# GpSimd drains its transfers in each pass of the slot loop of a routed expert layer, and once behind it

### What is the reference?

```python
c = cond(x, ...)                       # layer norms, side MLPs, one MLP over 6 parts
logits = einsum('bth,eh->bte', c, router_w) + router_b
topv, topi = top_k(logits, 2); gates = softmax(topv)
for e in range(8):                     # gate_w, up_w: 1024x256, down_w: 256x1024
    w = sum(gates * (topi == e), -1)
    h = silu(c @ gate_w[e].T) * (c @ up_w[e].T)
    acc += (h @ down_w[e].T) * w
out = x + acc
```

### What was edited?

In each pass of the loop GpSimd raises a semaphore that nobody waits for (`pool_held`) and executes `drain()`, behind the copy of the next indices and in front of the wait for `xt_done` and the gather. The test `not isinstance(s, int)` leaves out the three gathers ahead of the loop. Behind the loop the same pair stands once, in front of the last two scatters.

```diff
                 pool.wait_ge(next_copied, s - (EARLY - 1))
+                if not isinstance(s, int):
+                    pool.sem_inc(pool_held, 1)
+                    pool.drain()
                 pool.wait_ge(xt_done, s)
                 pool.sem_inc(pool_held, 1)
                 pool.indirect_dma_start(rows_of[:, 0, :], None, c_dram,
...
                 gather_slot(s + 3)
                 scatter(s)
                 gathered(s + 3)
+            pool.sem_inc(pool_held, 1)
+            pool.drain()
             for i in range(2):
                 pool.wait_ge(y_ready, ahead + (i + 2))
```

### Where does the old version spend its time?

How to read it: one execution, slowest core, us unless ns; L and a number is a source line. 1 busy time by engine, 2 the same in 40 slices (tenths; PEclk the granted TensorE clock), 3 DMA queues, 4 the chain that set the end, 5 groups by cost and what they waited for, 6 DMA issues and landing times.

```text
span 459.5 us, 15544 instructions
## 1 busy us (share of the span) xinstructions
PE 409.0 (89%) x5084; PEld 370.7 (81%) x5085; DVE 302.9 (66%) x775; ACT 256.1 (56%) x564; POOL 265.8 (58%) x338
## 2 busy tenths in 40 slices
PE   2788899999999986878999999998999999999990
PEld 2256687777779885778999999998999998999990
DVE  2688888888868975454666766765766666444440
ACT  1733455555865535455766766665767665454540
POOL 5866755555466054537567667665666677556451
PEclk9999999999999999898999999999999999999995
DMA  7999262110432405432454355255155222221221
GB/s 193 357 287 397 75 223 90 46 46 16 168 120 112 146 13 157 86 113 53 143 171 117 89 160 161 46 164 168 35 160 164 42 31 37 27 33 31 34 30 15
DMA packets 21248, 52.35 MB, mean 114 GB/s; under 512 B 6038, under 2 KB 14614, under 8 KB 19132
## 3 DMA queue, kind: packets, MB, share of 16 engines
q1 hardware_dynamic: 12028, 38.56, 25.0%
q0 software_dynamic: 9200, 13.53, 15.0%
HBM read 45.32 MB, written 8.98 MB: 118 GB/s over the span
## 4 chain that ended last, share of the span: by engine, by line
PE 52%; issue 13%; DVE 12%; DMA 9%; POOL 8%; ACT 2%; SPq 1%; DVEq 1%; POOLq 0%; ACTq 0%
PE bank L1658 33%; PE bank L1678 15%; DMA rows_of<-c_rows,idx_next 3%; DMA w_lo<-in_mlp_rows 3%; DVE area_n L1040 2%; POOL rstd L451 2%; DMA out<-area_n,scatter_i 2%; PE bank L1573 2%; PE bank L1612 1%; ACT area_n L700 1%; DVE w_hi L1075 1%; POOL slot_gate L615 1%; DVE stats L1050 1%; DVE area_n L1044 1%; POOL out L659 1%
## 5 line engine op out<-in xcount | busy, mean ns | idle before, releaser
L1658 PE MATMUL bank<-area_h,w_hi 128*128 128x128 f16 x2240 | 192.7, 220 | 7.6 <-DVE w_lo L1113 3.2
L1658 PEld LDWEIGHTS bank<-area_h,w_hi 128*128 128x128 f16 x2240 | 150.0, 98 | 11.1 <-issue 7.4
L1658 PE MATMUL bank<-area_h,w_lo 128*128 128x128 f16 x1120 | 154.9, 220 | 0.0
L1353 DVE SCALAR_TENSOR_TENSOR area_h<-bank,area_h 128x256 f32<-128x256 f32 x140 | 59.3, 424 | 93.8 <-PE bank L1658 72.8
L1678 PE MATMUL bank<-w_hi,area_h 128*128 128x256 f16 x560 | 99.6, 275 | 1.0 <-DVE area_h L1358 0.9
L1658 PEld LDWEIGHTS bank<-area_h,w_lo 128*128 128x128 f16 x1120 | 86.3, 98 | 0.0
L848 ACT ACTIVATE area_h<-bank 128x256 f32<-128x256 f32 x140 | 53.3, 382 | 55.7 <-PE bank L1658 45.0
L1678 PE MATMUL bank<-w_lo,area_h 128*128 128x256 f16 x280 | 77.1, 275 | 0.0
L855 ACT ACTIVATE area_h<-area_h 128x256 f16<-128x256 f32 x140 | 58.0, 415 | 19.8 <-DVE area_h L1353 18.8
L1113 DVE SCALAR_TENSOR_TENSOR w_lo<-staged,w_hi (+1 forms) x64 | 59.6, 964 | 10.7 <-ACT w_hi L743 9.4
L648 POOL DMA_INDIRECT out<-area_n,idx_now x29 | 50.9, 1755 | 26.0 <-POOL area_n L642 20.7
(11 more groups left out here) (226 smaller groups left out, 599.6 us busy)
## 6 DMA issues: line engine op xcount, KB each, us to landing
staged<-in_moe_w SPq DMA_DIRECT2D x16, 1536.0 KB
c_rows<-w_lo SPq DMA_DIRECT2D x8, 256.0 KB, 2.2
area_h<-in_x SPq DMA_DIRECT2D x1, 1536.0 KB, 15.4
area_x<-in_x_cols SPq DMA_DIRECT2D x5, 256.0 KB, 2.7
w_hi<-in_mlp_w SPq DMA_DIRECT2D x1, 768.0 KB
w_lo<-in_int_w SPq DMA_DIRECT2D x1, 768.0 KB, 13.3
area_x<-in_x_cols SPq DMA_DIRECT2D x1, 768.0 KB, 15.2
w_hi<-in_id_rows SPq DMA_DIRECT2D x1, 576.0 KB, 18.6
```

The costliest lines, as they stand in the source:

```text
L1353: v.scalar_tensor_tensor(hidden[:, q, :], ps_up[q], H_SCALE / W_SCALE, silu_g[:, q, :], ALU.mult, ALU.mult).then_inc(hidden_done, 1)
L1658: last = mm(ps[:, f * P:(f + 1) * P], part[:, col:col + P], x_t[:, xp * KC + k, :], start=(i == 0), stop=(i == 3 * KC - 1))
```

### How long did it take before?

| what | value |
|---|---|
| time, median of 3 runs | 463.49 us (463.08 to 463.52) |
| the profiled execution's own time, its span | 461.35 us, 459.5 us |
| TensorE busy | 409.0 us (89%) |
| VectorE, ScalarE, GpSimd busy | 302.9 us, 256.1 us, 265.8 us |
| scatters of the loop (L648) | 29, 1,755 ns each on GpSimd |
| gathers of rows (L610) | 32, 1,025 ns each on GpSimd |

### What did the forecast say?

GpSimd was to become the bound in place of TensorE, at 9.7 us a pass against 8.28: 28 times 1.4 us is 40 us, less about 2 us of lead, giving 501 us, between 480 and 526.

### What happened to the run time?

New time over old: 1.0509, so slower.

The changed kernel takes 485.55 us (median of 5 runs, 484.16 to 488.4) against 463.08 us before (median of 5): 1.0509 times as long, 95% interval 1.0472 to 1.0546, or 22.5 us more. Medians take in every execution; the ratios leave out the few executions that lay over 1.5% above the fastest of their kernel.

The account below looks back on a forecast made before the run.

Parts of the forecast that it names:

- both kinds of passes: GpSimd passes in the slot loop: 9.1 us at the short landing, in most passes, and 11.4 us at the long one.
- a scatter that takes 6.2 us to land: Loop passes where weight loads run: GpSimd's drain waits about 6.2 us for the previous scatter's landing before the gather.
- the predicted 11.4 us: Length of a GpSimd loop pass at the long landing, with landing, gather and scatter one after another.
- landing 3.90: Loop pass without weight loads: the drain waits for the previous scatter's landing, 3.90 us, ahead of the gather.
- 0.79 from the end of that wait to the gather: GpSimd's loop pass: 0.79 us from release to the next gather.
- gather to index copy 2.26: GpSimd's loop pass: 2.26 us from gather to index copy, 3.12 less the 0.86 us wait for the landing.
- index copy to scatter 2.12: GpSimd's loop pass: 2.12 us from the index copy to the scatter, taken from the kernel before.
- 4.5 and 0.79: Loop pass, scatter to gather: 4.5 us mean landing with the short one in most passes, then 0.79 us to the gather.
- 40: Loss over the loop: 28 passes, each 1.4 us longer, 40 us, all on the path.
- 2 us of lead: In the loop: lead of about 2 us that TensorE can eat first, taken off the 40 us.
- The drain behind the loop: Behind the loop, before the last two scatters: costs next to nothing, since the next instruction waits for the same landing.
- The opposite case: The drain ends once descriptors are handed over and falls into GpSimd's idle time: 463.5 us; within 0.2% had chance 0.06.

### Why was the prediction right on direction and on the main wait, and too high by 15 us?

The prediction said 501 us, 480 to 526 us; 485.55 us was measured.

**The main cause.** The drain makes GpSimd wait for the landing of the last scatter before it sends the next gather. Before, the gather went out about 3 us after the scatter's start, and the landing was waited for behind it. Now landing, gather and scatter follow one another, a pass of GpSimd takes 9.25 us where TensorE needs 8.2 us, and TensorE waits for rows: 24.6 us in 19 slots, against 4.0 us in one. It is the wait that costs: with the loop's drain replaced by a wait for the scatter's semaphore the kernel took 480.78 us, three quarters to four fifths of the loss.

**Where the loss comes from inside the loop.** In the profiled execution nine of the 28 passes take 10.0 to 11.4 us, 95.4 us together; the other 19 take 163.6 us, 8.6 us each. Against 8.28 us before these are 20.9 us and 6.3 us. The nine go with the weight loads, of which nine start after the loop's first scatter: with the loads of the loop cut from 3,072 columns to 128 the changed kernel took 464.39 us and the kernel before 455.91 us, a gap of 8.5 us in place of 22.5, and no pass of the changed kernel was over 9.3 us.

The prediction had both kinds of passes, and took the long ones to be the rarer. But it let GpSimd wait in a long pass for a scatter that takes 6.2 us to land, and that step failed in eight of the nine. There GpSimd waits for the gates, which land up to 7.62 us after their gather starts (21.0 us of waiting, 8 times; none with the small loads), and the drain behind that wait takes only 0.29 to 0.46 us. The copies of the gates and of the next indices, which are otherwise done while the scatter lands, then come behind the wait. Only in the first of the nine does the drain itself wait that long, 3.98 us, for a scatter that lands in 6.0 us. That the predicted 11.4 us for such a pass is also the longest one measured, 11.42 us, is luck: from scatter to gather it took 7.80 us where 6.99 had been summed, and from there to the next scatter 3.62 us in place of 4.38.

Before, a scatter took 6.2 us in a load as well (233.07 to 239.27), but GpSimd sat idle for only the last 0.86 us of it, since its copies and the next two gathers went out meanwhile.

The Trainium skill, DMA: Bandwidth & Descriptors, section Queues, rings and completion order, states that each transfer engine takes turns between the queues that have work, a whole packet at a time. The landing times agree in so far as they rise with the loads; in which order packets were served, no run here shows.

**The step that was mis-sized.** The prediction summed a pass without a load as landing 3.90, 0.79 from the end of that wait to the gather, gather to index copy 2.26 and index copy to scatter 2.12, 9.07 us. In the changed kernel a pass late in the loop (446.40 to 454.95) has 4.06, 0.85, 2.27 and 1.37 us, 8.55 us. The term that failed is the last: 2.12 us came from one pass of before, in which the index copy took 0.94 us beside VectorE's split of the weights. From the timelines of VectorE and GpSimd of before, the split in that pass, then split and copies of the next one:

```profile
238.34 1.83 DVE L1113 SCALAR_TENSOR_TENSOR w_lo<-staged,w_hi  x2 [0.36 <-ACT w_hi L743]
```

```profile
246.54 1.83 DVE L1113 SCALAR_TENSOR_TENSOR w_lo<-staged,w_hi  x2 [0.34 <-ACT w_hi L743]
```

```profile
246.70 0.84 POOL L640 COPY idx_now<-scatter_i 128x1 int32 x1
247.50 1.13 POOL L642 COPY area_n<-area_n 128x256 f32 x1
```

In 14 of the 28 passes of before the index copy took 0.69 to 0.95 us, and a split lay beside the copies in each of them. With the drain GpSimd reaches the copies later in the slot; a split lies beside them in one pass of 28, and they take mostly 0.19 and 0.39 us, the index copy never over 0.30. Over the 28 passes index copy to scatter is 1.39 us as a mean, 0.73 us less than summed, 20 us in all. The other terms came out a little longer: 5.45 us from scatter to gather in place of 5.29 (4.5 and 0.79) and 2.41 us from gather to index copy in place of 2.26, 9 us in all. So the passes became 27.1 us longer where the prediction had 40.

The Trainium skill, SBUF — State Buffer, section SBUF: two separate sides, states that a VectorE operation with two SBUF inputs and a GpSimd operation that reads SBUF exclude each other for the whole instruction, whichever starts first. The trace agrees: the 1.13 us copy ends at 248.63, just after the two splits end at 248.37, and the same copy takes 0.39 us where VectorE runs none. That the splits are the cause was not tried in a run of its own.

**What was missing.** At both ends of the loop. The prediction took off 2 us of lead; instead the first scatter came 4.7 us later (1.7 of them already there when the loop starts, most of the rest the first drain of 2.85 us), and the stretch behind the loop's last scatter became 4.8 us shorter. In the profiled executions 27.1 us in the passes and 4.7 us ahead of them, less 4.8 us at the end, is 27.0 us, the difference of the spans; that the two ends cancel is luck too. Of the 15 us by which the prediction was too high the last 4.5 are no term of it: they lie between the profiled executions (27.0 us) and the medians (22.5 us).

**The drain behind the loop.** It was said to cost next to nothing, since the next scatter waits for the same landing. The time agrees: with this drain alone the kernel took 0.9987 times the time of before (0.9945 to 1.0028). The reason was wrong: alone it took 7.5 us, and the end of the program became shorter by about as much as the gap behind the loop grew. In the changed kernel it took 2.87 us, and the next scatter waited longer, for ScalarE to write its rows, and not for the loop's last scatter.

**The opposite case,** a drain that ends once descriptors are handed over and costs nothing, is ruled out by the drain's length: in a pass late in the loop it took 1.99 us, until 0.16 us after the scatter's landing (4.06 less 3.90 us).

### What carries over to other kernels?

An engine that does not set the pace can be close to it: before, only 12 of the loop's gathers waited for TensorE, and the other 17 went out right behind GpSimd's own index copy. So add up its own chain for one pass, landings included, and compare it with the bound's pass before a wait is moved ahead of an issue. A wait for a landing is cheap where the engine has other work to put under it, and it belongs behind the next issue. Price such a chain from both kinds of passes, with and without bulk loads, and expect that the shift in phase changes what the engine's own copies collide with.

### What was not expected of the hardware?

In all four kernels here that have drains, the first one on GpSimd was long. In the changed kernel the first one took 2.85 us (205.59 to 208.44) with nothing of GpSimd's in flight, later ones 0.29 us where all had landed. Where the first drain stood behind the loop it took 7.5 us, both in the kernel with this drain alone and in the one with a semaphore wait in place of the loop's drain, and in both the last bytes had been moved about 5 us before it ended (439.1 to 444.1, and 464.4 to 469.5).

The end of the program goes with it. In the two kernels without any drain, the span ended 9.9 us after the start of the last scatter; in the four with a drain, 4.4 to 4.5 us after. The trace shows neither compute nor transfers in the longer gap. It looks as if the first drain brings forward something that the program otherwise pays at its end; that is a guess, what it is stays open, and an early drain alone was not tried.

TensorE's granted clock was lower where it waited: 0.96 and 0.97 of full speed (2.4 GHz) as means of the stretches 251 to 299 and 299 to 348 us of after, where the stretches of before from 240 to 440 us have 1.00. TensorE's busy time rose by 8.1 us beside the 20.6 us of added waits. Since no gather of the loop waited for TensorE after the change, the clock cost no extra time of its own that a run shows.
